# Modulation matmuls that wait for their weights alone, and the first block of a top-k stream moved into the stream before it

**Profiler page.** The page is one execution under the profiler, slowest core; times in us unless marked ns, Lnnn a source line. Parts: engine busy times, 40 slices in busy tenths (PEclk is TensorE's granted clock), DMA queues, the critical chain, the costliest instruction groups (busy, mean ns, idle before and its releaser), DMA issues.

```text
span 3593.4 us, 44733 instructions
## 1 busy us (share of the span) xinstructions
PE 3241.1 (90%) x16744; PEld 1636.4 (46%) x16744; DVE 1968.4 (55%) x4376; ACT 1557.9 (43%) x2634; POOL 582.5 (16%) x524
## 2 busy tenths in 40 slices
PE   7999898998799999799989899877779999999997
PEld 3344444433555555433434443345554544544444
DVE  3566454662112222356645366323338999998983
ACT  2555444553112111145553454413325767665562
POOL 2000000000000000000000000001004447455460
PEclk8999999998799999899999999978879999998798
DMA  2000000000200000200000000020000000000000
GB/s 97 4 9 1 1 1 6 1 1 1 107 6 6 6 0 9 78 1 7 7 1 1 3 4 1 1 108 1 1 1 12 1 7 1 7 1 7 1 1 12
DMA packets 11431, 46.76 MB, mean 13 GB/s; under 512 B 1376, under 2 KB 5728, under 8 KB 9568
## 3 DMA queue, kind: packets, MB, share of 16 engines
q1 hardware_dynamic: 10656, 42.00, 3.1%
q0 software_dynamic: 576, 2.10, 0.2%
HBM read 42.00 MB, written 2.10 MB: 12 GB/s over the span
## 4 chain that ended last, share of the span: by engine, by line
PE 79%; DVE 8%; ACT 7%; issue 3%; another core or an unknown queue 1%; POOL 1%; DMA 1%; SPq 0%; DVEq 0%; POOLq 0%; ACTq 0%
PE S L1298 14%; PE O L1312 7%; PE A L2031 6%; PE S L1825 5%; PE A L1275 3%; PE T L1832 3%; PE T L2041 3%; PE O L1837 3%; ACT pT L772 2%; PE S L1275 2%; PE T L1396 2%; PE T L1406 2%; PE T L1352 2%; PE A L1352 2%; PE A L1406 2%
## 5 line engine op out<-in xcount | busy, mean ns | idle before, releaser
L772 ACT ACTIVATE pT<-S 128x512 f32<-128x512 f32 x1024 | 558.2, 596 | 833.6 <-PE S L1298 832.0
L2229 DVE TENSOR_REDUCE negmax<-S 128x1 f32<-128x512 f32 x512 | 353.5, 690 | 639.5 <-PE A L1275 515.4
L622 POOL TENSOR_TENSOR pn<-probs 128x512 f32<-128x512 f32 x256 | 325.8, 1272 | 376.5 <-ACT probs L1038 360.8
L1298 PE MATMUL S<-W 32*128 32x512 f32 x1024 | 338.7, 653 | 40.0 <-ACT pT L772 39.0
L1298 PE MATMUL S<-stk 32*128 32x512 f32 x1024 | 337.4, 645 | 31.7 <-ACT pT L772 30.6
L2229 DVE TENSOR_REDUCE negmax<-A 128x1 f32<-128x512 f32 x512 | 348.7, 681 | 2.0 <-PE A L1275 1.9
L1275 PE MATMUL S<-stk 32*128 32x512 f32 x512 | 299.7, 666 | 7.2 <-DVE negmax L2229 6.4
L1275 PE MATMUL A<-stk 32*128 32x512 f32 x512 | 301.6, 670 | 0.0
L1275 PE MATMUL A<-W 32*128 32x512 f32 x512 | 290.1, 646 | 0.0
L1275 PE MATMUL S<-W 32*128 32x512 f32 x512 | 289.5, 645 | 0.6 <-DVE negmax L2229 0.5
L1045 ACT ACTIVATE pT<-T 128x512 f32<-128x512 f32 x256 | 152.7, 597 | 149.3 <-PE T L1832 146.9
(11 more groups left out here) (395 smaller groups left out, 5822.0 us busy)
## 6 DMA issues: line engine op xcount, KB each, us to landing
W<-in_w SPq DMA_DIRECT2D x4, 2048.0 KB, 12.9
cx<-in_ctxT SPq DMA_DIRECT2D x12, 512.0 KB, 3.8
W<-in_w SPq DMA_DIRECT2D x1, 4358.0 KB, 14.7
W<-in_w SPq DMA_DIRECT2D x1, 3328.0 KB, 16.5
stk<-in_pw SPq DMA_DIRECT2D x2, 1536.0 KB, 6.6
W<-in_w SPq DMA_DIRECT2D x1, 3072.0 KB, 14.7
stk<-in_pw SPq DMA_DIRECT2D x1, 2304.0 KB, 9.1
x_all<-in_x SPq DMA_DIRECT2D x4, 512.0 KB, 14.3
```

What stands on the lines that cost most here:

```text
L622: pool.tensor_tensor(pn[:, i % 3, :], probs[:, i % 2, :], probs2[:, i % 2, :], ALU.subtract).then_inc(pn_ready.handle, 1)
L772: act.activation(hT[:, i % 8, :], S[i % 2][:, :], ACT.Exp, scale=QSC).then_inc(exp_ready.handle, 1)
L1298: mm(S[i % 2][:, :], k[rows(r), g, t * P:(t + 1) * P], q[rows(r), g, :], start=True, stop=True).then_inc(second_psum.handle, 1)
L2229: dve.tensor_reduce(negmax[:, gg % 2, t, row:row + 1], F[i % 2][:, :], AX.X, ALU.max, negate=True).then_inc(max_ready.handle, 1)
```

**Old kernel.**

| what | value |
|---|---|
| time, median of 3 | 3593.96 us |
| profiled execution: its own time, span | 3595.22 us, 3593.4 us |
| TensorE matmul busy | 3241.1 us, 90% of the span |
| VectorE busy | 1968.4 us, 55% |
| ScalarE busy | 1557.9 us, 43% |
| GpSimd busy | 582.5 us, 16% |
| chain that ended last, by engine | TensorE 79%, VectorE 8%, ScalarE 7%, DMA 1% |
| mean granted TensorE clock | 0.924 of full speed |

**Task.**

```python
m = jax.nn.silu(mod) @ w_ada + b_ada          # modulation: shifts, scales, gates
...
h = _ln(x) * (1 + sc_msa) + sh_msa
h = _self_attn(h, w_qkv, b_qkv, w_so, b_so)   # windows of 128, rolled by 64
x = x + h * g_msa
h = _ln(x) * (1 + sc_mca) + sh_mca
h = _topk_cross_attn(h, context, w_q, b_q, w_kv, b_kv, w_co, b_co)   # top 16 of 512 scores
x = x + h * g_mca
h = _ln(x) * (1 + sc_mlp) + sh_mlp
h = _swiglu(h, w_m1, b_m1, w_m2, b_m2)
x = x + h * g_mlp
```

**Change tried.** Each layer's modulation weights get a semaphore of their own, and the modulation matmuls become a function that waits for it alone. In layers 1 and 3 it is called in the last steps of the layer before, ahead of the last down-projections of its feed-forward part; in layers 0 and 2 it stands where it stood. The weights of layer 2 are fetched before the router layer's x is done, and its gate matmuls alternate between two banks. VectorE starts the first norm of a layer before the small vectors and biases have landed. For the top-k stream, the norm, queries, keys and values of batch row 0 move from its own first steps into steps 12 to 19 of the local stream, with ScalarE's and VectorE's parts beside them. ScalarE's parts (the modulated half of the norm, and the copies out of PSUM for queries, keys and values) are the functions that the top-k stream had, with their names changed, in steps 13, 15, 18 and 19.

```diff
-        loaded = prog("loaded", [0] * 5, [3] * 4 + [0], unit=16)
+        pw_loaded = prog("pw_loaded", [0] * 5, [1] * 4 + [0], unit=16)
+        loaded = prog("loaded", [0] * 5, [2] * 4 + [0], unit=16)
...
+        def gate_bank(L, b, g):
+
+            return S[1 + (b % 2 if L == 2 else g // 512)]
...
                 if L == 2:
 
                     sp.wait_ge(pv_done.handle, pv_done.at(1, B - 1, KC))
+                sp.dma_start(stk[:, 0:pw], ins[f"pw{L}"]).then_inc(pw_loaded.handle, 16)
+                if L == 2:
                     sp.dma_start(W[:, 0:first], ins["w2"][:, 0:first]).then_inc(w_loaded.handle, 16)
                     sp.wait_ge(x_done.handle, x_done.at(1, B - 1, 1))
-                sp.dma_start(stk[:, 0:pw], ins[f"pw{L}"]).then_inc(loaded.handle, 16)
                 if L in (1, 3):
                     sp.dma_start(W[:, 0:first], ins[f"w{L}"][:, 0:first]).then_inc(w_loaded.handle, 16)
 
...
 
-            def prepare(L):
-
-                pe.wait_ge(loaded.handle, loaded.before(L, 3))
+            def modulations(L):
+
+                pe.wait_ge(pw_loaded.handle, pw_loaded.before(L, 1))
                 cols = MOD[L] * P + GATE[L]
                 c = condT if L < 2 else condS
                 for m in range(MOD[L]):
@@ -1170,15 +1207,23 @@
                         x = mm(S[0][:, m * B:(m + 1) * B], stk[:, k * cols + m * P:k * cols + (m + 1) * P], c[:, k, :],
                                start=k == 0, stop=k == KC - 1)
                 x.then_inc(prep_psum.handle, 1)
+
+            def prepare(L):
+
+                cols = MOD[L] * P + GATE[L]
                 if GATE[L]:
                     pe.wait_ge(condB_ready.handle, condB_ready.before(L, 1))
                 for b in range(B if GATE[L] else 0):
-                    pe.wait_ge(prep_read.handle, prep_read.before(L, b + 1))
+                    if L == 2:
+                        if b >= 2:
+                            pe.wait_ge(prep_read.handle, prep_read.before(L, b))
+                    else:
+                        pe.wait_ge(prep_read.handle, prep_read.before(L, b + 1))
                     lo = MOD[L] * P
                     for g in range(0, GATE[L], 512):
                         g1_ = min(g + 512, GATE[L])
                         for k in range(KC):
-                            x = mm(S[1 + g // 512][:, 0:g1_ - g], condB[:, k, b, :],
+                            x = mm(gate_bank(L, b, g)[:, 0:g1_ - g], condB[:, k, b, :],
                                    stk[:, k * cols + lo + g:k * cols + lo + g1_], start=k == 0, stop=k == KC - 1)
                     x.then_inc(prep_psum.handle, 1)
 
@@ -1190,6 +1235,7 @@
                     x.then_inc(ropeT_psum, 1)
                     pe.wait_ge(ropeT_ready, 2)
                 if L >= 2:
+                    pe.wait_ge(loaded.handle, loaded.before(L, 2))
...
+                            if u == STEPS + SPAN:
+                                pe.wait_ge(exp_ready.handle, exp_ready.before(L, G * STEPS))
+                                modulations(L + 1)
                             first_half(p, c)
...
                     if b + 2 < B:
                         pe.wait_ge(q_ready.handle, q_ready.before(L, 4 * b + 12))
+                    elif b + 2 == B:
+                        pe.wait_ge(q_ready.handle, q_ready.before(TOP, 4))
                     else:
-                        pe.wait_ge(out_read.handle, out_read.before(L, 2 * b))
+                        pe.wait_ge(v_out.handle, v_out.before(TOP, 2))
...
+                def first_top_turn():
+
+                    pe.wait_ge(out_read.handle, out_read.before(L, 4))
+                    for t in range(NT):
+                        pe.wait_ge(xn_ready.handle, xn_ready.before(TOP, t + 1))
+                        for k in range(KC):
+                            x = pe.transpose(X[k][:, t * P:(t + 1) * P], xn[:, t, k * P:(k + 1) * P], ident[:, :])
+                    x.then_inc(xT_psum.handle, 1)
+
+                def first_top_project(name, src, psum):
+
+                    for m in range(2):
+                        for k in range(KC):
+                            x = mm(X[m][:, :], w(TOP, name, k, m * P, (m + 1) * P), src[:, k, :], start=k == 0, stop=k == KC - 1)
+                        x.then_inc(psum.handle, 1)
+
+                def first_top_queries():
+
+                    pe.wait_ge(w_rest.handle, w_rest.before(3, 1))
+                    pe.wait_ge(xT_dve.handle, xT_dve.before(TOP, 1))
+                    pe.wait_ge(xT_act.handle, xT_act.before(TOP, 1))
+                    first_top_project("q2", xnT, q_psum)
+
+                def first_top_keys():
+
+                    pe.wait_ge(out_read.handle, out_read.before(L, 6))
+                    pe.wait_ge(cx_loaded.handle, cx_loaded.at(TOP, 0, 1))
+                    first_top_project("k2", cxT, k_psum)
+
+                def first_top_values():
+
+                    pe.wait_ge(k_ready.handle, k_ready.before(TOP, 2))
+                    for pair in range(2):
+                        for t in (2 * pair, 2 * pair + 1):
+                            o = (t % 2) * C
+                            for k in range(KC):
+                                x = mm(X[pair][:, o:o + C], cxT[:, k, t * P:(t + 1) * P], w(TOP, "v2", k), start=k == 0, stop=k == KC - 1)
+                        x.then_inc(v_psum.handle, 1)
+                    pe.wait_ge(v_psum.handle, v_psum.before(TOP, 2))
+                    pe.nop().then_inc(cx_used.handle, 1)
...
                             if c == 3 and b + 1 < B:
                                 queries(b + 1)
+                            if u == BLOCKS - 3:
+                                first_top_turn()
...
                             if c == 2 and b + 1 < B:
                                 values(b + 1)
+                            if u == BLOCKS - 2:
+                                first_top_queries()
+                            if u == BLOCKS + 1:
+                                first_top_keys()
+                            if u == BLOCKS + 2:
+                                first_top_values()
...
                 def filler(p, c):
-                    if 0 <= p + 1 < B:
+                    if 1 <= p + 1 < B:
                         if c == 0:
                             if p >= 2:
...
             for L in range(LAYERS):
+                if L in (0, 2):
+                    modulations(L)
                 prepare(L)
...
             def prepare(L):
-                dve.wait_ge(loaded.handle, loaded.before(L, 3))
                 if GATE[L]:
                     c = condT if L < 2 else condS
                     dve.tensor_copy(condB, c[:, :, :].rearrange("p k (b o) -> p k b o", o=1).to_broadcast([P, KC, B, P])).then_inc(condB_ready.handle, 1)
                 ln_stats(lambda t: x_all[:, t, :])
                 ln_apply(L, None, 1, lambda t: x_all[:, t, :])
+                dve.wait_ge(loaded.handle, loaded.before(L, 2))
                 dve.wait_ge(prep_psum.handle, prep_psum.before(L, 1))
...
+                def first_top_applied():
+
+                    dve.wait_ge(rstd_ready.handle, rstd_ready.before(TOP, 1))
+                    for t in range(NT):
+                        dve.tensor_scalar(xn[:, t, :], x_all[:, t, :], mv[:, t, 0:1], rstd[:, 1, t:t + 1], ALU.subtract, ALU.mult).then_inc(xn_ready.handle, 1)
+
+                def first_top_norm():
+
+                    dve.wait_ge(xT_psum.handle, xT_psum.before(TOP, 1))
+                    sc, sh = shift_scale(TOP, 0, 1, 0)
+                    dve.tensor_scalar(xnT[:, 0, :], X[0][:, :], sc, sh, ALU.mult, ALU.add).then_inc(xT_dve.handle, 1)
...
                             if c == 0 and 1 <= b + 1 < B:
                                 stats(b + 1)
+                            if u == BLOCKS - 4:
+                                stats(0)
...
+                            if u == BLOCKS - 4:
+                                first_top_applied()
+                            if u == BLOCKS - 3:
+                                first_top_norm()
...
-                    if 0 <= p + 2 < B:
+                    if 1 <= p + 2 < B:
                         if c == 60:
                             stats(p + 2)
```

More of the change, by code:

```diff
@@ L686, in _ @@
                 if L >= 2:
-                    pool.wait_ge(loaded.handle, loaded.before(L, 3))
+                    pool.wait_ge(loaded.handle, loaded.before(L, 2))
                     pool.sem_inc(passed, 1)
@@ L995, in rolled_out @@
                     x.then_inc(xT_act.handle, 1)
+                def first_top_norm():
+                    act.wait_ge(xT_psum.handle, xT_psum.before(TOP, 1))
+                    sc, sh = shift_scale(TOP, 0, 1, 1)
+                    act.activation(xnT[:, 1, :], X[1][:, :], ACT.Identity, bias=sh, scale=sc).then_inc(xT_act.handle, 1)
+                def first_top_queries():
+                    for m in range(2):
+                        act.wait_ge(q_psum.handle, q_psum.before(TOP, m + 1))
```

(24 more changed lines are left out.)

**Effect.** The edit saved 1.6% of the run time.

The kernel takes 3536.87 us (median of four runs, 3535.08 to 3539.66) where the kernel before took 3594.4 us (median of four, 3590.92 to 3595.18) beside it. The ratio is 0.9842, with a 95% interval of 0.9825 to 0.9860: 57.5 us less.

A forecast was written before the change was run, and what follows sets the result against it. The prediction took serial chains of transfer, matmuls and small vector steps where stages meet as the bound. Gains of 11 (layer 2), 6 (layer 3), 6 (layer 1) and 14 us (top-k) sum to 37 us: 3557 us, range 3543 to 3571.

The forecast's parts named there:

- The local steps stretch by 6 us: Local stream: about 14 us of moved TensorE work enters busy steps, charged 6 us, leaving 14 us of the 20 gained.
- the 20 us of the emptied stretch: Local stream's last write to first top-k maximum: of 25 us only the second norm, some 5 us, must stay.
- The block is longer than its gap, so 4 us of delay: Layer 3: modulation block ahead of the last down-projections exceeds the activation gap; 10.4 - 4 = 6 us gained.
- Two banks hide three vector steps: Layer 2 start: two gate banks hide three vector steps; with block and shorter bias transfer, 7.0 + 4 = 11 us.
- The 6 us of layer 1: Layer 1: 28 modulation matmuls at 0.22 us each should just fit their gap, gaining 6 us.
- 0 to 1 forecast: Layer 0: it waits for its transfers anyway, so a gain of 0 to 1 us.
- The rival by which the moved work would stall the local steps by more than 20 us: In-order queues stall local steps, modulation block fully delays down-projections; nothing gained, about 3602 us; chance of slower 0.03.

The follow-up runs named there:

- the modulation part alone: The whole change with its top-k hunks taken back, so the top-k stream starts with its own first row; 3556.61 us beside 3590.93 us before.
- the top-k part alone: Only the top-k hunks kept, modulation matmuls again behind all three transfers on one semaphore; 3568.94 us beside 3590.93 us before.
- half of the moved sums: The whole change, but the moved queries, keys and values sum over 128 of 256 channels; one execution, 3552.91 us beside 3593.81 us before.

**Why the prediction was too careful.**

The main cause of the outcome is that three serial blocks left the starts of stages, where nothing overlapped them: in the traces the start of layer 2 fell from 51.4 to 34.7 us, that of layer 3 from 65.6 to 55.2 us, and the stretch between the local and the top-k stream from 25.2 to 4.9 us, together 47.3 of 55.5 us. With the modulation part alone the kernel took 3556.61 us, with the top-k part alone 3568.94 us, each beside 3590.93 us before; the two gains add to 56.3 us, and the whole change gave 57.5 us. The prediction named these three places, with layer 1 as a fourth, and forecast 37 us in all. It failed in the prices that it set for them: the moved work of the top-k stream gave 7.5 us more than forecast, layer 2 5.7 us and layer 3 4.4 us more, layer 1 2.5 us less, and layer 0 gave the 1.4 us that the sum had left out. That makes the 53.4 us which the changed stretches gave in the traces; the other 4 us of the measured 57.5 us can't be given to a place.

**"The local steps stretch by 6 us" was the largest miss.** The forecast moved 14 us of TensorE work into steps where the engine was busy for 15.85 of 20 us, and charged 6 us. In fact the stream got 1.2 us shorter, in the four traces with the whole moved work by 1.1 to 1.4 us. The row that it read, from 2620 to 2640 us, has a granted clock of 0.51 beside the busy time, and the forecast made nothing of it. The windows of the stream from 160 us after its start to its end show what this meant, first before the change (length; busy time and count of TensorE, weight loads, VectorE, ScalarE, GpSimd; granted clock; DMA share; GB/s):

```profile
2602.04:2676.04 74.00, 53.34 (x592) 42.55 (x590) 31.31 (x58) 17.24 (x35) 0.00 (x0) 0.75 0.01 1
```

then after it:

```profile
2570.29:2643.09 72.80, 55.98 (x638) 41.57 (x637) 34.74 (x71) 23.15 (x44) 3.81 (x4) 0.93 0.03 8
```

TensorE's busy time rose by 2.6 us only, and the granted clock from 0.75 to 0.93. The moved transposes, projections for queries and keys, and values were busy for 1.97, 7.40 and 3.62 us there, 13.0 us, so the size of the moved work was forecast well. That leaves at most 43.0 us of the 55.98 us for the stream's own matmuls, which took 53.34 us before: at least 10.3 us came back. TensorE's idle time fell by 3.8 us, from 20.66 to 16.82 us. Groups of the stream's own score matmuls, the second scores (one line) and the first scores (two), before and after (count, busy time, mean ns of one; the groups run beside each other, so their busy times don't add):

```profile
L1681 PE MATMUL S<-hid 32*128 32x128 f32 x128 | 13.9, 378 | 6.7 <-issue 3.9 <-ACT pT L968 2.8
L1686 PE MATMUL S<-hid 32*128 32x128 f32 x56 | 11.7, 370 | 0.0
L1686 PE MATMUL A<-hid 32*128 32x128 f32 x56 | 11.7, 370 | 0.0
```

```profile
L1730 PE MATMUL S<-hid 32*128 32x128 f32 x128 | 9.3, 282 | 2.9 <-ACT pT L974 2.9
L1735 PE MATMUL S<-hid 32*128 32x128 f32 x56 | 8.7, 298 | 0.0
L1735 PE MATMUL A<-hid 32*128 32x128 f32 x56 | 8.7, 298 | 0.0
```

The same matmuls took 378 ns before and 282 ns after, 370 and 298; 48 other second scores went the other way, from 283 to 319 ns. The busy share that the forecast read as a full engine was in good part small matmuls at the lower clock. The clock was 0.75 in both traces without the moved work and 0.93 in all four with the whole of it. That the clock paid for most of the work, and idle time for the rest, is read from these rows; no run held the clock while moving the work. With half of the moved sums left out the stream was another 3.6 us shorter, so the work isn't free; it is paid. The other half of this term, the 20 us of the emptied stretch, was right: 20.3 us.

**"The block is longer than its gap, so 4 us of delay" at layer 3 used the price of the wrong clock.** The 10.41 us were measured behind a transfer in which TensorE had stood still for 8.6 us, at a granted clock of 0.50, as the window of that block before the change shows:

```profile
2407.84:2418.25 10.41, 10.40 (x48) 10.31 (x48) 3.75 (x13) 0.00 (x0) 1.27 (x2) 0.50 0.75 314
```

In its new place the block follows dense matmuls. The windows of the kernel after, over the blocks of layer 1 (927.58 to 937.46 us) and layer 3 (2354.89 to 2360.44 us):

```profile
924.00:928.00 4.00, 4.00 (x14) 1.94 (x12) 0.00 (x0) 1.59 (x3) 0.00 (x0) 1.00 0.00 0
928.00:932.00 4.00, 4.00 (x29) 4.00 (x28) 0.00 (x0) 3.97 (x3) 0.00 (x0) 0.73 0.02 4
932.00:936.00 4.00, 4.00 (x20) 4.00 (x21) 0.00 (x0) 1.40 (x1) 0.00 (x0) 0.50 0.00 0
...
2354.00:2358.00 4.00, 4.00 (x32) 3.49 (x30) 0.00 (x0) 2.94 (x4) 0.00 (x0) 1.00 0.00 0
```

At layer 3 the 48 records ran in 5.55 us, nearly all of it at full clock, inside the activation gap of 5.7 us (2355.06 to 2360.76), so that the down-projections weren't delayed at all: 10.4 us gained, not 6. This hung on the clock: in the execution with one gate bank at layer 2 instead of two, the same block took 7.60 us there at a mean clock of 0.69, and the start of layer 3 was 1.3 us longer. The place itself was worth nothing. With the block moved behind the down-projections it was done before the biases landed, and the first gate matmul came 9.20 us behind the last down-projection, with the block in front 9.24 us. What counted was that the block no longer waited for the biases.

**"Two banks hide three vector steps" at layer 2 missed what the banks let go.** The forecast was 11 us, the start gained 16.7 us. With one bank instead of two and all else changed, 6.7 us of that came back, where three vector steps of 0.7 us make 2. The second bank takes the first two rows' gate matmuls out from behind VectorE's first step, and with it out from behind the bias transfer: they began at 1466.1 us, while it was in flight (VectorE's first step behind it starts at 1469.0 us). The other 10.0 us are about what was forecast for the block and the shorter transfer (7.0 us, and 9.51 down to 6.74 us in the run with one bank).

**The 6 us of layer 1 were mis-sized in the other direction.** Its 28 matmuls are 56 records in the trace, and the block took 12.1 us before, twice the price that the forecast used; the 48 records of layer 3 are 24 matmuls. In the profiled execution it ran at full clock only at first, as the windows above show, and took 9.88 us in a gap that was 5.71 us before the change. So the down-projections ended 5.5 us later against the last up-projection (26.68 us, 21.19 before). With the modulation part alone the clock was 1.00 through the first four microseconds of the block, it took 7.07 us, and layer 1 gained 6.8 us instead of 3.5. With the block behind the down-projections this start was the shortest of all, 39.27 us where the four traces with the block in front have 40.99 to 44.32 us, so in these traces the new place cost time at layer 1. Nor can the rest be reached there: the router now waits for its context, which landed 14.96 us after its issue, behind 4358 KB of weights on the same queue. With the block behind the down-projections the router still waited 2.97 us for it. In the Trainium skill, "DMA: Bandwidth & Descriptors", section "Queues, rings and completion order", descriptors on each DMA engine are taken in ring order. The trace agrees: the weights, issued 0.8 us earlier, landed after 14.5 us, and these 512 KB after 15.0 us, where the median of the twelve such transfers is 3.8 us.

The smaller terms: layer 0 gained 1.4 us (0 to 1 forecast), because its block starts at the landing of its own weights, at 10.2 and not 12.1 us. The rival by which the moved work would stall the local steps by more than 20 us didn't come: the stream is shorter. Its 3602 us lie 8 us above the kernel before, and the prediction shows no sum for them.

**What to carry to other kernels.**

Price a block that moves at the granted clock of the place where it will stand, and not of the place that it leaves: here the same 48 records took 10.41 us behind a wait, and 5.55 to 7.66 us behind dense matmuls, by how long the clock held. Ask of a wait on several things at once which part of the work behind it needs which of them; splitting one semaphore in two took a block of 10.4 us off the path at layer 3, in both of the places that were tried. And a busy engine at a low clock can have more room than its busy share says, as in the local stream here: look at the clock beside the share before charging moved work in full.

**What the runs showed of the hardware.**

The granted clock fell in the middle of a block in which, by the profile, TensorE was never idle: in the windows of layer 1 above it is busy for 4.00 of 4.00 us in each, in the last two its weight loads as well, and the clock went from 1.00 to 0.73 to 0.50 while it ran matmuls of 4 columns. In the Trainium skill, "TensorE: Matmul & The Clock Gate", section "Part 1: The HAM clock gate", the clock is set by how busy the engine has lately been. By the profile's busy time the trace does not agree with that here. The moment of the fall moved between executions of the same block: it took 9.88 and 9.86 us in two, 7.07 us in two others.

The lower clock can also outlast dense matmuls. The top-k stream starts at a granted clock of 0.50 in all four traces with the whole of the moved work, and it rises 19.2 us behind the first maximum. With half of the moved sums it rose 67.3 us behind it. The windows from the first maximum to the rise, for the whole change and then for half of the sums:

```profile
2648.00:2667.20 19.20, 17.51 (x29) 6.27 (x28) 18.76 (x49) 10.60 (x16) 6.05 (x5) 0.50 0.00 0
```

```profile
2640.44:2707.70 67.26, 65.56 (x145) 28.36 (x144) 37.98 (x98) 25.11 (x40) 13.93 (x11) 0.50 0.00 0
```

From 2645.41 us on TensorE had, by the profile, no pause in the second one, and yet the clock stayed at its lower level. This is what made that stream long: by VectorE's 33rd maximum it was 22.4 us behind the whole change (75.76 and 53.37 us), and at the end 20.8 us (910.66 and 889.90 us); the six other traces have 886.7 to 892.2 us. The stream's own instructions were the same in all. From this one execution it can't be told whether the missing work or chance held the clock down; that stays open.
